# Deferring the DMA transposes of quantized FFN weights behind the next load, and splitting them 4 to 4 between DMA and TensorE

### What does this kernel compute?

```python
# x [8, 2048, 1024], 16 heads
q, k, v = x @ Wq.T + bq, x @ Wk.T + bk, x @ Wv.T + bv
scores = einsum('bhqd,bhkd->bhqk', q, k) * scale * exp(-alpha * |i - j|)
x = layernorm(x + (softmax(scores) @ v) @ Wo.T + bo)

def fp4_quant_dequant(x):                 # blocks of 16
    scale = maximum(max(abs(xb)) / 6, 1e-12)
    idx = searchsorted(_MID, abs(xb / scale))
    return _GRID[idx] * sign(xb) * scale
def fp4_linear(x, w):
    return fp4_quant_dequant(x) @ fp4_quant_dequant(w).T

h = silu(fp4_linear(x, w_gate)) * fp4_linear(x, w_up)   # w: [2816, 1024]
x = layernorm(x + fp4_linear(h, w_down))                # w_down: [1024, 2816]
```

### What does the change do?

The DMA transposes of a chunk are kept back in `pend_tp` and emitted one chunk later, after the next chunk's load (and, for the quantized chunks, after its quantization) has been emitted, with a wait for the values of their own chunk. The waits that stood on SyncE's queue ahead of the transposes go with them. A last call behind the loop emits those of the final chunk. Of the 8 column blocks of a chunk, 4 are now transposed by DMA (8 transposes) and 4 by TensorE, in place of 6 and 2.

```diff
--- before.py
+++ after.py
@@ -744,6 +744,7 @@
                     ps_tp5t = ps_tp5.__enter__()
                     wqo_reads = [0, 0]
                     wqo_dmat = [0, 0]
+                    pend_tp = None
                     wT_done = 0
                     wgq_r = wgq_dram.rearrange("(r p) c -> p r c", p=128)
                     for w_src, wTa, preq, dbgk in ((wg_h, wgTa, 4, "d_wgq"),
@@ -761,7 +762,6 @@
                                 p.do("sync", lambda e, ch=ch, wq3=wq3: e.dma_start(
                                     out=wq3, in_=wgq_r[:, 2 * ch:2 * ch + 2, :]), dS, 16)
                                 p.wait("tensor", dS, dS.n)
-                                p.wait("sync", dS, dS.n)
                             else:
                                 p.wait("sync", sV, q_end[par])
                                 p.wait("sync", dS, dS.n)
@@ -775,22 +775,39 @@
                                 emit_quant(wst.ap()[:, par * I_FF:par * I_FF + 2 * D],
                                            2 * D, qb, wqop)
                                 q_end[par] = sV.n
-                                p.wait("sync", sV, q_end[par])
                                 p.wait("tensor", sV, sV.n)
-                            wqo_dmat[par] = spread_transposes(
-                                [(wTa[:, j, (2 * ch + r2) * 128:(2 * ch + r2 + 1) * 128],
-                                  wq3[:, r2, j * 128:(j + 1) * 128])
-                                 for j in range(6) for r2 in range(2)], tW[par])
+                            if pend_tp is not None:
+                                pend_tp()
+                            qv = q_end[par]
+                            dv = dS.n
+
+                            def mk_pend(par=par, wTa=wTa, wq3=wq3, ch=ch,
+                                        qv=qv, dv=dv, direct=(ch < preq)):
+                                def go():
+                                    if direct:
+                                        p.wait("sync", dS, dv)
+                                    else:
+                                        p.wait("sync", sV, qv)
+                                    wqo_dmat[par] = spread_transposes(
+                                        [(wTa[:, j, (2 * ch + r2) * 128:
+                                               (2 * ch + r2 + 1) * 128],
+                                          wq3[:, r2, j * 128:(j + 1) * 128])
+                                         for j in range(4) for r2 in range(2)],
+                                        tW[par])
+                                return go
+                            pend_tp = mk_pend()
                             wqo_reads[par], wT_done = emit_pe_tp(
                                 [(wTa[:, j, 2 * ch * 128:(2 * ch + 2) * 128],
                                   [wq3[:, r2, j * 128:(j + 1) * 128] for r2 in range(2)])
-                                 for j in range(6, NCT)], ps_tp5t)
+                                 for j in range(4, NCT)], ps_tp5t)
                             if debug and dbgk is not None:
                                 p.wait("gpsimd", sV, sV.n)
                                 p.wait("gpsimd", dS, dS.n)
                                 p.do("gpsimd", lambda e, ch=ch, dbgk=dbgk, wq3=wq3: e.dma_start(
                                     out=dbg[dbgk].rearrange("(r p) c -> p r c", p=128)[:, 2 * ch:2 * ch + 2, :],
                                     in_=wq3), dG, 16)
+                    if pend_tp is not None:
+                        pend_tp()
 
                 ps_tp5.__exit__(None, None, None)
                 with nc.sbuf_tensor("hbuf", [128, 2 * I_FF], F32) as hbuf, \
```

### What did one profiled run look like?

How to read it: one execution, slowest core, us unless ns; L and a number is a source line. 1 busy time by engine, 2 the same in 40 slices (tenths; PEclk the granted TensorE clock), 3 DMA queues, 4 the chain that set the end, 5 groups by cost and what they waited for, 6 DMA issues and landing times.

```text
span 3610.0 us, 25456 instructions; the slowest of 8 cores (3577.5 to 3610.0 us)
## 1 busy us (share of the span) xinstructions
PE 1536.0 (43%) x6922; PEld 529.9 (15%) x6922; DVE 2185.6 (61%) x3124; ACT 980.0 (27%) x892; POOL 32.0 (1%) x53
## 2 busy tenths in 40 slices
PE   5785545545545554564000000000003666666198
PEld 3331111111111111121000000000001222222143
DVE  2006778877778777836880444444443888888433
ACT  1114444444444444434110101011001222222022
POOL 0000000000000000000000000000000000000000
PEclk9777667666676667676555555555556899888589
DMA  4110000000000000033101111111110011111244
GB/s 70 24 24 28 17 21 25 17 25 20 17 25 17 17 18 12 12 104 141 35 24 52 32 32 32 32 32 32 32 32 21 22 43 37 44 37 44 80 173 159
DMA packets 133790, 149.85 MB, mean 42 GB/s; under 512 B 101906, under 2 KB 101906, under 8 KB 133650
## 3 DMA queue, kind: packets, MB, share of 16 engines
q1 hardware_dynamic: 118530, 99.45, 9.3%
q0 software_dynamic: 10512, 31.99, 3.7%
q10 hardware_dynamic: 4608, 16.78, 1.2%
HBM read 104.35 MB, written 36.18 MB: 39 GB/s over the span
## 4 chain that ended last, share of the span: by engine, by line
DVE 44%; PE 17%; issue 12%; SPq 10%; ACT 8%; DMA 8%; DVEq 1%; ACTq 0%; POOL 0%; POOLq 0%
DVE SDr L524 12%; SPq L204 10%; ACT PT L536 5%; PE ps_o L933 4%; PE ps_q L328 4%; DVE qc L188 3%; DVE qxn L158 3%; DVE qr L151 3%; DVE qc L178 2%; DVE qm L183 2%; DVE qc L185 2%; DVE qc L160 2%; PE ps_q L348 2%; PE ps_av L472 2%; DVE hbuf L846 2%
## 5 line engine op out<-in xcount | busy, mean ns | idle before, releaser
L524 DVE TENSOR_TENSOR SDr<-ps_s,Wd 128x512 f32<-128x512 f32 x1024 | 631.6, 685 | 299.2 <-PE ps_s L498 239.8
L536 ACT ACTIVATE PT<-SDr 128x2048 bf16<-128x2048 f32 x256 | 475.2, 1904 | 442.6 <-DVE SDr L524 435.4
L498 PE MATMUL ps_s<-QT,KT 64*128 64x512 bf16 x1024 | 262.1, 503 | 431.4 <-DVE SDr L524 429.8
L164 ACT ACTIVATE qcc<-qc 128x1024 bf16<-128x1024 bf16 (+1 forms) x84 | 99.1, 1180 | 1227.9 <-DVE qc L160 1227.9
L216 PE MATMUL ps_tp<-idn,wqo 128*128 128x128 bf16 x88 | 12.9, 300 | 841.2 <-DVE wqo L189 781.7
L472 PE MATMUL ps_av<-PT,VV 128*64 128x512 bf16 x1024 | 274.8, 529 | 184.2 <-DVE QT L562 184.2
L827 PE MATMUL ps_g<-wgT,x1qT 128*128 128x512 bf16 (+1 forms) x768 | 211.3, 428 | 197.4 <-DVE hbuf L846 181.7
L479 PE MATMUL ps_d<-PT,ones 128*64 128x512 bf16 x1024 | 269.2, 517 | 0.0
L151 DVE TENSOR_REDUCE qr<-wst 128x64 f32<-128x1024 f32 x36 | 43.9, 1220 | 354.4 <-DMA wst<-wu 215.9
L833 PE MATMUL ps_u<-wuT,x1qT 128*128 128x512 bf16 (+1 forms) x768 | 183.0, 384 | 0.0
L498 PEld LDWEIGHTS ps_s<-QT,KT 64*128 64x128 bf16 x1024 | 59.2, 97 | 760.4 <-issue 760.3
(11 more groups left out here) (110 smaller groups left out, 2124.5 us busy)
## 6 DMA issues: line engine op xcount, KB each, us to landing
awst<-wd SPq DMA_DIRECT2D x16, 704.0 KB
wst<-wu SPq DMA_DIRECT2D x11, 1024.0 KB
hqT_scr<-hqT POOLq DMA_DIRECT2D x16, 704.0 KB, 3.4
hin<-hqT_scr SPq DMA_DIRECT2D x16, 704.0 KB
xres<-x SPq DMA_DIRECT2D x16, 512.0 KB, 4.1
x_scr<-ra ACTq DMA_DIRECT2D x16, 512.0 KB, 2.9
x1sl<-x_scr SPq DMA_DIRECT2D x8, 1024.0 KB
x1in<-x_scr SPq DMA_DIRECT2D x16, 512.0 KB
```

What stands on the lines that cost most here:

```text
L498: e.matmul(out=ps.ap()[:, b2 * 512:b2 * 512 + QC], lhsT=KTa[rq0:rq0 + 64, hp, kt * 128:(kt + 1) * 128], rhs=QTa[rq0:rq0 + 64, hp, qc * QC: ...
L524: return e.tensor_tensor(out=SDr.ap()[:, s8 * 512:(s8 + 1) * 512], in0=ps.ap()[:, b2 * 512:b2 * 512 + QC], in1=wd_ap, op=ALU.mult)
L536: e.activation(out=PT.ap()[:, 4 * g * QC:(4 * g + 4) * QC], in_=SDr.ap()[:, r8 * 2048:(r8 + 1) * 2048], func=AF.Exp), sA, 1)
```

### What were the times without the change?

| | |
|---|---|
| time, median of 3 runs | 3595.1 us (3593.85 to 3597.46) |
| profiled execution | 3611.64 us, span of its slowest core (core 6) 3610.0 us |
| spans of the eight cores | 3577.5 to 3610.0 us |
| VectorE (DVE) busy | 2185.6 us, 61% |
| TensorE (PE) busy | 1536.0 us, 43% |
| ScalarE (ACT) busy | 980.0 us, 27% |
| share of the chain that ended last: DMA transposes on SyncE's queue (SPq L204) | 10% |
| weight preparation, 1905 to 2770 us: granted clock | 0.50 |
| gate and up stage, 2770 to 3400 us: PE and DVE busy, granted clock | 375.28 and 491.43 us, 0.84 |

### Faster or slower?

The edit saved 10.0% of the run time.

Ten runs of the changed kernel have a median of 3237.3 us (3234.49 to 3258.33), ten of the kernel before 3596.28 us. The ratio is 0.8996, 95% interval 0.8971 to 0.902: 359 us less. The forecast was 3240 us.

What follows compares the result with a forecast made beforehand. VectorE was to set the pace of the gate and up weight stage, with loads and transposes beside its quantization. Savings of 318, 35 and 5 us sum to 358, 3595 to 3237; predicted 3240 us, 3222 to 3268, faster 0.97.

Steps and rivals of the forecast that it cites:

- The pace of a hidden chunk: Gate and up weight quantization: a chunk takes 25.3 us, not 43.99; 18.7 us less in each of 17 steps, 318 us.
- the tail: Before the first gate matmul: four transposes fewer, 5 us less.
- The prequantized chunks: Four chunks read back already quantized: about 12.8 us each, not 19.0; first quantization near 1947, not 1983, 35 us less.
- The ways to the other side: Weight stage: transposes beside a 1 MB load stretch from 1.26 to over 5.3 us each, kernel near 3610; slower 0.02.
- A shorter rest for TensorE: Matmul stages: a lower granted clock would cost tens of us and not turn the sign; no chance of its own.

### Why was the prediction right?

The kernel fell from 3596.28 to 3237.3 us; the forecast was 3240 us, from a sum of 358 us against 359 measured. The mechanism was the one forecast. That the sums agree to 1 us is closer than the terms warrant: one was 3 us too small and another 1.5 too large, and ten runs of the changed kernel lie between 3234 and 3258 us. **The main cause:** in a queue that runs in order, the next chunk's 1 MB load stood behind twelve DMA transposes that take 1.26 us each to issue, and VectorE could only start when it had landed, 5.3 us after its own issue. That made VectorE idle 19.6 us of every 44.0 us chunk. With the load issued ahead, VectorE's own work sets the pace, 25.4 us, and 18.6 us are gone from each of 17 steps. Three runs show it: with the load alone moved to ScalarE's queue, and the transposes left as they were, the kernel took 3247.7 us; with the transposes deferred but still twelve, 3241.4 us; with eight transposes but the old order, 3484.0 us.

- **The pace of a hidden chunk.** It was read from an earlier stage of the same kernel, which does the same quantization with its load already hidden and eight copies instead of four: 27.18 us, less two pairs of copies at 0.92, gives 25.3. The trace after has 25.4. This term, 18.7 us in each of 17 steps, was 318 of the 358 us; with the tail it was put at 323 and measured 321.5. Here the reader should look first: a stage of the same program that already runs the way the change intends is a better price than a sum of busy times, which leaves out the gaps between instructions. VectorE is busy for 21.7 of the 25.6 us of a chunk after (2002.24 to 2027.84); priced by that, each step would have come out some 4 us too short, over 60 us in all.
- **The prequantized chunks.** The four chunks of w_gate that are read back already quantized were put at 12.8 us each in place of 19.0, and take 11.7. The forecast added 2.7 us to the eight issues, for the landing of the last transpose and the issue of a load. The trace after has 1.7: the load comes 1.3 us behind the end of the eight issues, since a transpose lands 2.3 us after the start of its issue and 1.2 us of that are the issue itself, and takes under 0.5. Four chunks shorter by 6.2 us make only 25 of the 35 us forecast; the rest, which the prediction doesn't spell out, is that the first f32 load no longer stands behind the fourth chunk's transposes. It is issued 37.9 us behind the first read-back (1882.38 to 1920.26), 75.9 before. The gain was 37.8 us, not 35 (the prediction's own start times, 1983 and 1947, give 36).
- **The tail.** Four transposes fewer behind the last chunk were to save 5 us. The first gate matmul waits 9.7 us for them, and 15.7 before.
- **Where the two halves of the change add up.** They don't: the split alone saved 111 us (3595.3 to 3484.0), the deferral alone 354, both together 359. Four transposes are worth 5.0 us a chunk while they are on the path. Once off it they are worth nothing there, and two more copies by VectorE cost 0.9 us a chunk; what the 4-4 split gives back against the old split, both deferred, is the read-back of the prequantized chunks (15 us: 43.7 against 59.1) and the tail (6 us: 9.7 against 15.7), whose pace is still that of the transposes.
- **The ways to the other side.** Transposes beside a load might have stretched until eight outlast the old chunk. (That would take 5.5 us each, not the 5.3 that the prediction names: 8 x 5.3 is 42.4, under 44.) Their issue did not stretch: eight took 10.03 us with a load issued directly ahead of them and 10.02 without. Their landing did: the first two behind that load landed 5.2 and 4.2 us after their issue, against a median of 2.3. But the case arises once. In the quantized chunks the load is issued 15 us ahead of the next transposes and lands in about 5.2, so the two hardly meet, and what a constant overlap would cost is not shown. The load did not become a limit either when it was made twice (3243.4 us, 25.45 us a chunk). The Trainium skill, DMA: Bandwidth & Descriptors, section Rules for kernel authors, says that a transpose next to ordinary DMAs needs nothing, that is, no wait between the two. That row says nothing of time; by these numbers the pace of issue holds and the landing can be later. A shorter rest for TensorE might have lowered its clock behind it: from the first gate matmul to the end of the span core 6 took 839.2 us before and 844.0 after, core 0 837.3 and 842.9, core 3 839.2 and 836.4, with a granted clock of 0.85 on core 6 both times. The mean of the eight cores is 838.8 us before and 840.2 after: no loss of tens of us.

The Trainium skill, DMA: Bandwidth & Descriptors, section Issuing engines are not separate DMA queues, says that issuing from several engines only saves the time the sequencer takes to issue, usually small relative to the DMA. The first half fits the run with the load moved to ScalarE's queue, where the load no longer waits while SyncE's queue issues transposes. The second does not hold for these transposes: one takes 1.26 us to issue and lands 2.3 us after the start of its issue. Twelve issues took 15.1 us, three times the 5.2 us in which the 1 MB load lands, and taking the load out from behind them was worth 348 of the 359 us.

### What carries over to other kernels?

Look for a producer's load that stands behind its consumer's stores or transposes on one in-order queue: the sign is an engine that waits for a load in every iteration although two buffers are there (here 19.6 of every 44.0 us). Issue the load ahead, or from another queue, and price the result from a stage that already runs hidden. Once the queue is off the path, moving work from it to the engine that sets the pace costs time there; it pays only where the queue is still the limit.

### What did the runs show of the hardware that was not expected?

The pace at which DMA transposes are issued hardly depended on what ran beside them: twelve took 15.12 us both with VectorE waiting and beside a quantization, and eight 10.02 to 10.03 us with or without a load issued directly ahead. A few blocks in each trace took longer, on core 6 up to 11.04 us for eight in the changed kernel and 16.47 for twelve in the kernel before; what held them up is not known. When a transpose lands did depend on it: right behind a 1 MB load the first ones landed 5.2, 4.2 and 3.2 us after their issue, in the changed kernel as in the one with twelve deferred transposes (5.1, 4.2 and 3.2), where the median is 2.3. The load itself was little slower for it: VectorE's first reduction came 5.8 us behind its issue (1920.26 to 1926.1), and 5.6 before, where no transpose followed it (1977.52 to 1983.1). From ScalarE's queue the 1 MB load landed within 4.8 to 6.4 us (median 5.2).

In the profiled execution of the kernel with doubled loads the down product ran at different clocks on two cores. The matmuls of core 2 (span 3266.0 us), and then of core 0 (3241.2 us), as count, min/median/max ns, first and last start:

```profile
L955 PE MATMUL ps_o<-wdT,hin x689: 435/437/634, 3069.7 to 3254.9; 128*128 128x512 bf16 x173
```

```profile
L955 PE MATMUL ps_o<-wdT,hin x704: 377/379/631, 3075.1 to 3230.4; 128*128 128x512 bf16 x176
```

A matmul took 437 ns on core 2 and 379 on core 0, at a mean granted clock of 0.80 and 0.97 in the last 165 us, and the stage 185 and 155 us. Such a difference between cores of one execution is larger than what the two splits of the transposes differ by, which is why these were told apart by their chunks and not by the span.
